# A graph layer on one core: extra edges in two lists, one of them without a selection

**Trace summary.** How to read it: one execution, slowest core, us unless ns; L and a number is a source line. 1 busy time by engine, 2 the same in 40 slices (tenths; PEclk the granted TensorE clock), 3 DMA queues, 4 the chain that set the end, 5 groups by cost and what they waited for, 6 DMA issues and landing times.

```text
span 1754.3 us, 32796 instructions
## 1 busy us (share of the span) xinstructions
PE 1698.5 (97%) x8516; PEld 1397.3 (80%) x8516; DVE 1661.0 (95%) x4724; ACT 1293.7 (74%) x2201; POOL 1080.8 (62%) x1209
## 2 busy tenths in 40 slices
PE   6999999999999999999999999999999999999994
PEld 4888888788887888788887888878888788878873
DVE  6899999999999999999999999999999999999995
ACT  3777777777777787777777787777777777777763
POOL 3667676676676676576675776766676676332232
PEclk8999999999999999999999999999999999999997
DMA  3798888788888788788888878888888888777752
GB/s 132 195 276 240 247 244 258 239 235 266 235 254 245 239 251 251 238 241 260 243 253 247 244 247 253 231 247 257 237 256 248 242 250 250 246 245 246 242 207 78
DMA packets 150725, 417.25 MB, mean 238 GB/s; under 512 B 48244, under 2 KB 48494, under 8 KB 150536
## 3 DMA queue, kind: packets, MB, share of 16 engines
q1 hardware_dynamic: 100710, 311.49, 56.4%
q0 software_dynamic: 48768, 103.63, 21.4%
q10 hardware_dynamic: 1058, 0.01, 0.0%
HBM read 185.84 MB, written 233.42 MB: 239 GB/s over the span
## 4 chain that ended last, share of the span: by engine, by line
PE 86%; DVE 8%; issue 3%; ACT 2%; DMA 0%; DVEq 0%; POOLq 0%; SPq 0%; ACTq 0%
PE pT L1274 9%; PE pR L1210 9%; PE pR L1211 9%; PE pR L1214 9%; PE pL L1214 9%; PE pL L1210 9%; PE pL L1211 9%; PE pA L1210 5%; PE pA L1211 5%; PE pA L1315 5%; PE pA L1214 5%; DVE z_T_lo L680 2%; DVE y_rows L665 1%; DVE xst_bn L676 1%; DVE yst_bn L671 1%
## 5 line engine op out<-in xcount | busy, mean ns | idle before, releaser
L469 POOL DMA_INDIRECT dense_edges<-rec_stage x504 | 606.6, 1203 | 208.9 <-issue 115.9
L1035 ACT ACTIVATE z_rows<-x_rows,xst_rs_nm 128x511 f32<-128x511 f32 x392 | 296.5, 804 | 168.8 <-DVE xst_rs_nm L647 166.8
L1210 PE MATMUL pL<-ws_hi,z_T_hi 128*128 128x512 f32 x784 | 318.0, 406 | 0.5 <-ACT z_T_hi L1051 0.3
L1210 PE MATMUL pR<-ws_hi,z_T_hi 128*128 128x512 f32 x784 | 317.9, 406 | 0.0
L1211 PE MATMUL pL<-ws_lo,z_T_hi 128*128 128x512 f32 x784 | 309.2, 394 | 0.0
L1211 PE MATMUL pR<-ws_lo,z_T_hi 128*128 128x512 f32 x784 | 309.2, 394 | 0.0
L1035 ACT ACTIVATE out_rows<-y_rows,yst_rs_nm 128x512 f32<-128x512 f32 x392 | 296.7, 807 | 0.0
L671 DVE BATCH_NORM_STATS2 yst_bn<-y_rows 128x6 f32<-128x512 f32 x392 | 270.6, 690 | 6.8
L676 DVE BATCH_NORM_STATS2 xst_bn<-x_rows 128x6 f32<-128x512 f32 x392 | 264.3, 674 | 0.2 <-issue 0.2
L680 DVE TENSOR_TENSOR z_T_lo<-pT,z_T_hi 128x1024 fp32r<-128x1024 f32 x196 | 237.4, 1211 | 3.0 <-ACT z_T_hi L1051 3.0
L481 POOL DMA_INDIRECT dst_rows<-in_x,edge_idx x102 | 102.4, 1004 | 201.6 <-DVE ya_rows L801 186.2
(11 more groups left out here) (140 smaller groups left out, 3168.5 us busy)
## 6 DMA issues: line engine op xcount, KB each, us to landing
pass_b_sums<-sums SPq DMA_DIRECT2D x196, 514.0 KB
x_rows<-in_x SPq DMA_DIRECT2D x196, 512.0 KB
result<-out_rows SPq DMA_DIRECT2D x196, 512.0 KB
dense_edges<-rec_stage POOLq DMA_INDIRECT x504
edge_idx<-dense_edges SPq DMA_DIRECT2D x102, 1.5 KB
src_rows<-in_x,edge_idx POOLq DMA_INDIRECT x102
dst_rows<-in_x,edge_idx POOLq DMA_INDIRECT x102, 4.1
dst_sums<-pass_b_sums,edge_idx POOLq DMA_INDIRECT x102, 4.7
```

Source lines behind the costliest of these rows:

```text
L469: pool.indirect_dma_start(out=dense[:, :], out_offset=bass.IndirectOffsetOnAxis(ap=STG[:, u, j, 3:4], axis=0), in_=STG[:, u, j, 0:3], in_o ...
L1035: return a.activation(to, rows, ACT.Identity, bias=st[4][:, slot, t:t + 1], scale=st[3][:, slot, t:t + 1])
L1210: m_.matmul(bank, chunk(hi, k), w_hi[:, k, :], start=start and k == K_ORDER[0], stop=False)
```

**Timings so far.**

- time, median of 3 (lowest to highest): 1753.58 us (1753.37 to 1755.39)
- profiled execution, its time / its span: 1756.05 / 1754.3 us
- PE (TensorE matmul) busy: 1698.5 us, 97%
- DVE (VectorE) busy: 1661.0 us, 95%
- ACT (ScalarE) busy: 1293.7 us, 74%
- POOL (GpSimd) busy: 1080.8 us, 62%
- PE's share of the chain that ended last: 86%
- mean granted TensorE clock: 0.99 of full

**Reference program.**

```python
h = layer_norm(x, gamma, beta)
summed = segment_sum(h[src], dst, 50000)
cnt = segment_sum(1, dst, 50000)
mean = summed / max(cnt, 1)
out = relu(mean @ W_l.T + b_l + h @ W_r.T) + x
result = layernorm(x + out)            # no gamma, no beta
```

**Modification.** The extra edges are listed by how many a node has. Nodes with exactly one extra edge go to one list (kind ONE, windows of 128 rows that don't overlap), all other extra edges to another (MANY, windows of 123 with 5 more, as before); a kind TWO is in the code and has no windows. The sizes of the lists are set from the numbers of nodes and edges: with 12,500 extra edges 78 windows of ONE and 24 of MANY. In a window of ONE there is no mask, no count and no transpose of destinations; the differences are transposed, and the count is the constant 2. The plan `planned()` sorts all windows by how far into the edges they reach and puts each in the first free round for which the scatters and pass B's sums are ready. No round has a single step, so the steps end with round 97. In the prologue the place of every edge in its list comes from prefix sums (scans) on VectorE and a matmul with a triangle; three of the four record fields are copied by ScalarE ahead of its weights, the fourth after them; and the flag is tested after round 0, where all engines tested it ahead of the weights and the first loads of x before.

```diff
+class Window(Step):
+
+
+    def __init__(self, at, total, kind, nth, begins, ready, blocks):
+        super().__init__(at, total)
+        self.kind, self.nth, self.begins, self.ready, self.blocks = kind, nth, begins, ready, blocks
...
     MORE = max(E - N, 0)
-    NW = max(-(-MORE // STRIDE), 1)
-    ROWS = NW * STRIDE + WINDOW
     QB = C // P
+    ONES = MORE * math.exp(-MORE / N)
+    TWOS = 0
+    REST = max(MORE - ONES - 2 * TWOS, 0)
+    COUNTS = tuple(-(-int(n + 2 * math.sqrt(v)) // per) for n, v, per in (
+        (ONES, ONES, WINDOW), (TWOS, TWOS, WINDOW), (REST, 3 * REST, STRIDE)))
+    PITCH = (WINDOW, 2 * WINDOW, STRIDE)
+    CAPS = tuple(n * pitch for n, pitch in zip(COUNTS, PITCH))
+    BASES = tuple(sum(CAPS[:i]) for i in range(3))
+    SLOPES = tuple((cap - spread) / C for cap, spread in zip(CAPS, SPREAD))
+    NW = sum(COUNTS)
+    ROWS = LANES * -(-(sum(CAPS) + WINDOW) // LANES)
...
-    def first_steps():
-
-        firsts, singles = [], []
-        while not firsts or firsts[-1] < NG:
-            q = len(firsts)
-            firsts.append(2 * q - len(singles))
-            later = [w for w in range(max(q - GATHER, 0), NW) if ready_step(w) < NG - 1]
-            if q > GATHER and later and all(ready_step(w) + 2 <= 2 * (w + GATHER) - len(singles) - 1 for w in later):
-                singles.append(q)
-        return firsts, singles
...
-    ROUNDS = len(FIRSTS) - 1
+    ROUNDS = NG // PAIR
     TAIL = ROUNDS + 1
-    LAST = max(ROUNDS + 2, NW + OUT + 1)
+    GROUP_ROUNDS = range(SCATTERS)
 
     def first_step(q):
-        return FIRSTS[q] if 0 <= q <= ROUNDS else 2 * q if q < 0 else FIRSTS[ROUNDS] + 2 * (q - ROUNDS)
-
-    GROUP_ROUNDS = [q for q in range(-1, 2 * SCATTERS) if q not in SINGLES][:SCATTERS]
-
-    def groups_for(w):
-        return min(-(-blocks_for(w) // QUOTA), SCATTERS) if w >= 0 else 0
-
-    for w in range(NW):
-        assert GROUP_ROUNDS[groups_for(w) - 1] < w + INDEX - 1
-        assert PER_BLOCK * blocks_for(w) + MARGIN < GROUP * (ready_step(w) + 1) or ready_step(w) == NG - 1
+        return PAIR * q
...
+    def planned():
+
+        found = []
+        for kind in (ONE, TWO, MANY):
+            for j in range(COUNTS[kind - 1]):
+                end = PITCH[kind - 1] * j + (2 if kind == TWO else 1) * WINDOW
+                blocks = min(math.ceil(end / SLOPES[kind - 1]), C)
+                rows = PER_BLOCK * blocks + MARGIN
+                found.append((blocks, kind, j, rows // GROUP if rows < N - GROUP else NG - 1))
+        windows, q = [], GATHER - 1
+        for at, (blocks, kind, j, ready) in enumerate(sorted(found)):
+            q += 1
+            while (GROUP_ROUNDS[groups_for(blocks) - 1] >= q - GATHER + INDEX - 1
+                   or first_step(q) < min(ready + 3, NG)):
+                q += 1
+            windows.append(Window(at, NW, kind, j, q - GATHER, ready, blocks))
+        return windows
+
+    WINDOWS = planned()
+    NO_WINDOW = Window(-1, NW, 0, 0, 0, 0, 0)
+    BY_ROUND = {w.begins: w for w in WINDOWS}
...
+            v.tensor_tensor(same_next[:, :], e_x[:, 0:C + 4], e_x[:, 1:C + 5], ALU.is_equal).then_inc(s_equal, 1)
             v.tensor_tensor(f_v[:, :], e_run[:, :], e_d[:, :], ALU.is_equal)
-            link(v.tensor_tensor(f_b[:, :], f_b[:, :], f_nl[:, :], ALU.add))
-            v.tensor_tensor(f_a[:, 0:QB], e_d[:, 0:C:P], late[:, :], ALU.is_gt)
-            link(v.tensor_tensor(f_v[:, :], f_v[:, :], f_b[:, :], ALU.subtract))
-            link(v.tensor_tensor(f_v[:, 0:QB], f_v[:, 0:QB], f_a[:, 0:QB], ALU.add))
-            link(v.reduce_sum(v_sum[:, :], f_v[:, :], AX.X))
-            link(v.tensor_scalar(v_sum[:, :], v_sum[:, :], float(C), None, ALU.add))
-            link(v.tensor_scalar(f_b[0:1, 0:1], e_d[0:1, 0:1], 0.0, None, ALU.not_equal))
-            v.tensor_tensor(v_sum[0:1, :], v_sum[0:1, :], f_b[0:1, 0:1], ALU.add).then_inc(s_viol, 1)
-            dve.wait_ge(s_viol, 1)
-
-            def records(i, ready):
-
-                dve.wait_ge(s_fieldp, ready)
-                return v.tensor_copy(REC[:, 0:C, i].rearrange("c (p q) -> c q p", q=QB),
-                                     FIELD_BANKS[i][0:P, 0:C].rearrange("c (q p) -> c q p", q=QB)).then_inc(s_rec, 1)
-
-            dve.wait_ge(s_flagp, 1)
-            v.tensor_copy(flag[:, :], PL[0][0:1, 0:1]).then_inc(s_flag, 1)
-            for i in range(4):
-                records(i, i + 1)
-            dve.wait_ge(s_small, 48)
-            v.tensor_scalar(gcol[:, :], gcol[:, :], 0.5, None, ALU.mult).then_inc(s_half, 1)
+            dve.wait_ge(s_equal, 1)
+            v.tensor_tensor(first_more[:, :], same_next[:, 0:C + 1], same_next[:, 1:C + 2], ALU.is_lt)
+            link(v.tensor_tensor(last_more[:, :], same_next[:, 2:C + 3], same_next[:, 3:C + 4], ALU.is_gt))
+            v.memset(listed[:, 1, :], 0.0)
+            link(v.tensor_tensor(listed[:, 0, :], first_more[:, 1:C + 1], last_more[:, 0:C], ALU.mult))
+
+            def counted_up(i):
+                return v.tensor_tensor_scan(seen[:, i, :], listed[:, i, :], listed[:, i, :], 0.0, ALU.add, ALU.bypass)
+
+            link(counted_up(0))
+            v.tensor_tensor(listed[:, 2, :], more[:, :], listed[:, 0, :], ALU.is_gt)
+            link(counted_up(1))
+            counted_up(2).then_inc(s_seen, 1)
+            v.tensor_tensor(f_a[:, :], e_next[:, :], e_d[:, :], ALU.subtract)
+            v.tensor_tensor(checks[:, 0:QB], e_d[:, 0:C:P], late[:, :], ALU.is_gt)
+            dve.wait_ge(s_seenp, 1)
+            link(v.tensor_tensor(shift[:, :], top[:, :], SEEN_BANK[0:P, 0:3], ALU.subtract))
+            for i in range(3):
+                v.scalar_tensor_tensor(out=place[:, i, :], in0=seen[:, i, :], scalar=shift[:, i:i + 1],
+                                       in1=listed[:, i, :], op0=ALU.add, op1=ALU.mult).then_inc(s_place, 1)
...
+            def flag_copied():
+                dve.wait_ge(s_flagp, 1)
+                v.tensor_copy(flag[:, :], FLAG_BANK[0:1, 0:1]).then_inc(s_flag, 1)
...
             def window_total(w):
-                dve.wait_ge(a_rc, w.times(1, 1))
+                if w.kind == MANY:
+                    dve.wait_ge(a_rc, w.nth + 1)
+                    share = RC[:, w.nth % 2:w.nth % 2 + 1]
+                else:
+                    share = -1 / 2 if w.kind == ONE else -2 / 3
...
                 def selected():
                     if ending.exists():
-                        scale_of(ya, ending, a_ysd, a_yrs, a_ynm)
+                        scale_of(ya, ending, a_ysd, a_yrs, a_ynm, ending.times(1, 1))
+                    if selecting.kind == MANY:
+                        same_dst(selecting)
+                    if selecting.kind == TWO:
+                        second_source_added(selecting)
                     if selecting.exists():
-                        same_dst(selecting)
                         minus_difference(selecting)
+                    if selecting.kind == MANY:
                         counted(selecting)
...
+            gamma_halved()
+            violations_begun()
+            for q in range(-1, 1):
+                one_round(q)
...
+            field_columns(3, [(not_more, same)] + [(place[:, i, :], same) for i in range(3)])
...
-            def summed_differences(w):
-                pe.wait_ge(a_sel, w.times(1, 1))
+            def differences_transposed(w):
                 pe.wait_ge(a_diff, w.times(1, 1))
-                for k in range(KC):
-                    last = m_.matmul(chunk(PU, k), chunk(ZG[:, w.slot(2), :], k), SEL[:, :], start=True, stop=True)
+                if w.plus(-1).exists():
+                    pe.wait_ge(a_lo, w.plus(-1).times(1, 1))
+                else:
+                    pe.wait_ge(s_wlo, 2 * KC)
+                if w.kind == MANY:
+                    pe.wait_ge(a_sel, w.nth + 1)
+                    for k in range(KC):
+                        last = m_.matmul(chunk(PU, k), chunk(ZG[:, w.slot(2), :], k), SEL[:, :], start=True, stop=True)
+                else:
+                    last = transposed(PU, ZG[:, w.slot(2), :])
                 last.then_inc(a_U, 1)
...
-                if q >= TAIL and gathered.exists():
+                if q >= TAIL and gathered.kind == MANY:
                     dst_columns(gathered)
                 if selecting.exists():
                     window_product(selecting)
-                if q < TAIL and gathered.exists():
+                if q < TAIL and gathered.kind == MANY:
...
+            weights_folded()
+            for q in range(FIRST, 1):
+                one_round(q)
+
             def fast():
-                weights_folded()
-                for q in range(FIRST, LAST):
+                for q in range(1, LAST):
```

More of the change, by code:

```diff
@@ L28 @@
+import math
 import concourse.bass as bass
@@ L41 @@
 MARGIN = 200
+SPREAD = (100, 0, 100)
+ONE, TWO, MANY = 1, 2, 3
 FIRST = -3
@@ L148, in gnn_kernel @@
         ident, ones = sb("ident", [LANES, LANES]), sb("ones", [LANES, LANES])
```

(141 more changed lines are left out.)

185 lines of the change are left out of this document (117 added, 68 removed).

**Predicted.** The prediction took TensorE to bound the kernel until about 1700 us and summed 1753.6 - 43 (cheaper windows) - 15 (windows moved) + 31 (tail) - 2 (cheaper tail windows) = 1725 us, range 1710 to 1742.

**After the run.** The edit saved 2.7% of the run time.

The changed kernel takes 1706.52 us (median of 4, 1703.59 to 1708.47), beside 1753.65 us of the kernel before in the same comparison (median of 4). The ratio is 0.9729, with an interval of 0.9717 to 0.9741: 47 us, or 2.7%, faster.

A forecast was written before the change was run, and what follows sets the result against it.

The forecast's parts named there:

- TensorE bounds the full part: Until about 1700 us: TensorE bounds the kernel, busy in 20.00 of 20 us of a stretch, VectorE in 19.5.
- the step that failed: Full part: 1200 us less 140 steps leaves 3.8 us for a window, with no term for waits that the change removes.
- The number of windows stays at 102: Extra-edge windows: 102 before, and again 102 as 78 of single edges and 24 of the others; some 72 single-edge in the full part.
- 0.6 us of TensorE saved in a single-edge window: Full part: four transposes replace eight selection instructions and the destination transpose goes, 0.5 + 0.12 us a window, -43 us.
- the four windows that move: Full part: four windows leave it to run behind the last step, 4 x 3.8 = 15 us less there.
- the step at 6.6 us: Full part: 24 matmuls about 0.235 us apart and eight transposes of about 0.95 us make a step 6.6 us.
- VectorE doesn't become the limit: Single-edge windows: VectorE loses mask, count and three small operations, about 1.0 us, more than TensorE loses.
- Nine windows rather than five behind the steps: Behind the last step: four more tail rounds of about 8 us, +31 us, less 2 us for cheaper windows.
- The prologue at 0: Prologue: earlier loads of x against VectorE's scans and more TensorE terms in the fourth field, 0 with 5 us either way.

**Why the prediction was too small.**

The main cause of the measured outcome is shown: a single-edge window has less work on TensorE, which paces the kernel, and less on VectorE, which had held TensorE up in the kernel before. The kernel before without its single-step rounds took 1756.1 us, the changed kernel 1706.5 us, and the changed kernel with such rounds put back 1708.5 us: about 50 us come from the two lists, the 3 us that their longer prologue costs taken off, and next to nothing from the rounds. In the full part, from step 1's product to the last step's last matmuls, the lists gave 53.6 us (1622.7 to 1569.1 us in the profiled executions). Added up from start to start on TensorE, 40.5 us of them are instructions that are gone: four of a selection's eight (0.45 us) and the destination transpose (0.11 us) in 72 windows. Another 15.0 us are holds by VectorE that are gone. The products of windows are 3.6 us shorter and the steps' other matmuls 5.8 us longer; why isn't settled.

Each of the two was taken back alone. With the four transposes replaced by four matmuls with the identity (0.89 us in place of 0.43), 30.5 us of the gain were lost, 32.5 in the full part. With 1.28 us of idle VectorE work a window and TensorE's saving kept, 30.5 us were lost as well.

- **TensorE bounds the full part.** Right. Adding 0.45 us of TensorE to each of 72 windows cost 32.5 us there, all of it. That it was busy for 20.00 of 20 us in the kernel before didn't mean that it never waited, as the step that failed shows.
- **The number of windows stays at 102, with 72 single-edge ones in the full part.** Right: the changed trace has 72 of them among 93 windows in the full part.
- **0.6 us of TensorE saved in a single-edge window, -43 us in all.** Right in the mechanism and close in size: 0.45 us for four transposes in place of eight instructions and 0.11 us for the destination transpose, 40.5 us in all. The mean of one instruction, 272 to 282 ns in every group, doesn't give the cost; the distance of starts does, 0.11 us for each. The Trainium skill, "TensorE: Matmul & The Clock Gate", section on PE-mode transpose, puts a transpose of 128x128 in one kernel's context at about 275 ns, right after a figure for bf16. The f32 transposes of this trace agree with it in their own duration, 272 ns; but four of them that follow each other hold the engine for 0.44 us only.
- **Nothing but TensorE's own work counts in the full part: a window costs 3.8 us, a single-step round nothing more, and VectorE's relief, about 1.0 us a window, nothing.** This is the step that failed. My sum had no term for waits that the change removes, and there were two kinds, both of TensorE for VectorE.
  - In the rounds with one step nothing lay between a window's selection and its product, and TensorE stood still for 12.2 us in eight of them. Seven of these eight waits ended with VectorE's read of the window before, which stood behind mask and count. In the kernel before, with those rounds alone given a second step, the full part went from 1649.9 to 1622.7 us, -27 us, where I had only -15 us for the four windows that move. Behind the steps it gave 29.6 us back, so the kernel took 1756.1 us beside 1753.9.
  - In most other rounds the selection itself had to wait for VectorE's difference, which stood behind the mask. With two steps in every round VectorE released 83 of 93 selections of the kernel before (each started within 0.16 us of the end of the difference); in the changed kernel it released none. Such a selection costs about 0.14 us more in the median than one whose difference is ready, ten of them cost about 0.5 us more, and together they are the 15.0 us. How much of this comes from the mask ahead of the difference and how much from VectorE's load as a whole wasn't tried alone; with 1.28 us of idle work behind the difference VectorE released 19 of 93. With VectorE's relief kept and the transposes undone (identity matmuls) the full part was still 21.1 us shorter than that of the kernel before with two steps in every round, of which the destination transposes explain 7.8.

  I had divided 1200 us less 140 steps by 73 windows, which spread the waits over all windows. It also had the step at 6.6 us, since its eight transposes stood at 0.95 us; they take 0.79 us and the step 6.49 us.
- **VectorE doesn't become the limit.** True of the changed kernel, and told with too much ease. It had lost 1.07 us a window; with 0.59 us put back the time rose by 8 us, and with 1.00 us by 21 us.
- **Nine windows rather than five behind the steps, +31 us less 2 us.** Right: 84.4 us in place of 57.8, +26.6 us; with two steps in every round of the kernel before it was 87.4 us, so four more windows cost 29.6 us and cheaper ones gave 3.0 back. A tail round of the changed kernel takes 7.3 us on the mean (selections or transposes start from 1625.06 to 1683.21 us, eight intervals), beside 8.2 us before (1702.46 to 1735.40, four intervals).
- **The prologue at 0, 5 us either way.** Measured +3.2 us. The scans end in time: VectorE sums the weights from 20.23 us, where it began at 20.74. What comes later is the end of the weights: the check of the edges, which was done by 16 us, now stands between the low parts of the weights and the folded bias, 2.7 us from 35.70 us on, and TensorE waits for the last low part until 40.53 us, where it started at 38.38 before. That makes about 2 of the 3.2 us. Most of the third passes between there and step 1's product: from 41 to 45 us the granted clock is 0.67 of full, where it was 1.00 before, and step 1's eight transposes take 1.63 us to the next start in place of 1.03. This is read from the timelines and wasn't tried alone.

In sum: full part -80.8 us in place of -58, tail +26.6 in place of +29, prologue +3.2 in place of 0. The 23 us that the full part gave beyond the forecast are 12 us of waits in the single-step rounds and 15 us of holds ahead of the selections, less 2.5 us by which TensorE's own saving fell short of 43 and 2 us of other differences. The medians differ by 47 us and the profiled executions by 51.

The prologue's last wait, from the timeline of the changed kernel:

```profile
35.70 0.67 DVE L647 TENSOR_TENSOR y_rows<-y_rows,outa_rows 125x500 f32<-125x500 f32 x1
...
38.41 0.67 DVE L699 TENSOR_SCALAR out_rows<-pA 1x512 f32<-1x512 f32 x1
...
39.78 0.69 DVE L690 TENSOR_TENSOR ws_lo<-out_rows,ws_hi 128x512 fp32r<-128x512 f32 x1
...
40.53 0.50 PE L1352 MATMUL pL<-ws_hi,z_T_hi 128*128 128x512 f32 x1 [1.76 <-DVE ws_lo L690]
```

The check of the edges (L647 and what follows it) runs ahead of the bias row (L699), from which the last weight and its low part (L690) are made.

**What to carry to other kernels.**

Before dividing a stretch's time by the number of its items, look for rounds of another shape in it: a round with less filler work between a stage and its consumer has a wait of its own, and that wait is a term of the sum. Price short pipelined matmuls by the distance of their starts, not by their mean duration, and look at whether their operands were ready: a distance can hold a wait. When two engines are both busy for more than 90% of the time, compare the end of the slower stage's output with the start of its reader, window by window; a reader that always starts the same short time after it is waiting. When the engine that paced this kernel was relieved, the second busiest decided how much of the relief arrived, so both had to lose work; idle work of several sizes on the second one shows how close it follows.

**What the runs showed of the hardware.**

- A busy share of 100% hid waits. In the kernel with two idle operations TensorE was busy for 1199.76 of 1200 us, and yet its full part was 7.3 us longer than that of the changed kernel: the steps' transposes held it longer (from start to start 121.6 us for 146 steps, 0.83 us each, beside 116.3 us for 147, 0.79 us each).
- A matmul group released at the last moment cost more than the idle time shown. Selections of the kernel before that started 0.146 us after VectorE's difference ended had their weight load only 0.03 us ahead of them in place of 0.23 us, and their second instruction followed after 0.184 us in place of 0.109. In the full part of the kernel before with two steps in every round, this and the delay ahead of the selection came to 15.0 us, of which the profile's waits show 2.4.
- An f32 transpose of 128x128 was one instruction on TensorE and an f32 matmul of the same shape two, each 0.11 us from the next at full clock: 0.44 us for four chunks beside 0.89.
- Behind the steps, where TensorE works for 13 to 15 of 20 us, the granted clock varied from stretch to stretch: 0.91 and 0.68 of full in two neighbouring stretches of 20 us, full being the 2.4 GHz level. The four executions of the changed kernel, from 1703.59 to 1708.47 us, go in the order of their mean granted clock (0.989, 0.987, 0.985, 0.985). Whether the clock makes the difference between them wasn't tried.
